# Mixture-of-experts tail of a decoder layer: two fixed tiles per expert, shared half tiles for the rest, and result rows added in HBM

## The chip, the cores and the metric

One core of a Trainium2 chip runs the kernel. The metric is the device time of one execution in microseconds; each time below is the median of several executions unless it is said to be that of the profiled one.

## The reference

A decoder layer in float32 on 2048 tokens (4 x 512) of width 512, cut here to its last part:

```python
x = layernorm(x + attention(x))                      # 16 heads, causal
x = layernorm(x + hashed_ffn(x, token_ids, context)) # one of 4 experts by token id
logits = x @ gate                                    # x is x2 in the kernel; 32 experts
w, idx = top_k(softmax(logits), 4); w = w / w.sum()
for each token and each of its 4 experts e:          # 8192 pairs
    g, u = split(x @ gate_up_proj[e])                # 512 -> 2 x 192
    y += w[e] * ((u * silu(g)) @ down_proj[e])       # 192 -> 512
x = layernorm(x + y)
```

How many pairs an expert gets depends on the data. Counted from the reference on its inputs, the 32 experts get 202 to 315 pairs each: 14 have 256 or fewer, and 18 have between 1 and 59 more than 256, 429 together.

## The kernel before

Four stages follow one another, each ending in a barrier of all engines: attention, the hashed FFN (which leaves x2 in HBM, `x2_rows`), and the three at issue.

**Dispatch** (`stage_dispatch`). VectorE turns the counts of pairs per expert and token tile into a slot for each pair (`slots_of_groups`), with each expert's pairs starting at a new tile of 128, writes a plan (expert of a tile, whether it changed, weight slot, whether the tile is used) and then builds a table of pair numbers and weights by tile and place. The table is a loop over 19 token tiles: VectorE compares (L1475, L1477), GpSimd and ScalarE multiply (L1393, L1409), TensorE adds up in PSUM (L1512). SyncE loads x2 by token meanwhile and, once the plan is made, the first four weight sets. A weight set of one expert is 768 KB up and 384 KB down.

**Experts** (`stage_experts`). A tile is 128 pairs. GpSimd copies an index column and gathers 128 rows of x2 (L1584, L1586), four tiles ahead. TensorE turns the rows (L1683), multiplies by the up weights (L1697, 4 chunks of 384 columns), turns the gated h (L1708) and multiplies by the down weights (L1718, 2 chunks of 512 columns). ScalarE copies from PSUM and computes silu, VectorE multiplies and scales into one of four y buffers (L1664). GpSimd stores the 128 rows of y by an indirect DMA to `y_rows`, one row per pair (L1597); every pair has its own row, so stores need no order among each other. SyncE loads weights four tiles ahead, conditionally: only for a tile whose expert is new. Tiles 0 to 63 run as a head of four and a hardware loop of four tiles a pass (`run_steps`); after that a hardware loop of eight passes asks for each group of four whether it has pairs (L1556, L1558) and skips it if not. On this data 82 tiles are filled and 84 run.

**Finish** (`stage_finish`). For each of 16 token tiles SyncE loads the four y rows of every token (1 MB, L1774), GpSimd adds x2 (L1801), VectorE adds the four parts in two steps (L1832, L1836) and takes mean and variance (L1838, L1840), GpSimd makes the reciprocal root and shift in three small operations (L1808, L1810, L1812), ScalarE norms (L1786) and issues the output store (L1789).

## Time and profile before

| | us |
|---|---|
| median of 3 runs | 1079.69 |
| lowest, highest | 1067.05, 1081.19 |
| the profiled execution | 1066.9 |
| its span, first to last instruction | 1064.8 |
| dispatch, about | 459 to 521 |
| experts, about | 521 to 993 |
| finish | 993.28 to 1064.8 |

The mean granted TensorE clock over the span is 0.907 of full speed. In the rows below, an engine's busy time is that of its own instructions; register, branch, semaphore and DMA-issuing instructions aren't in it. PEld is the weight load of TensorE. The letter q after an engine marks its sequencer. L numbers are lines of the kernel before. An arrow with a name is what ended the idle time before an instruction.

### The profile page before, as it was taken

To read this page: it belongs to the slowest core of one execution; us is meant where nothing else is said; L and a number is where in the kernel's file an instruction comes from. 1 tells how busy PE (TensorE), PEld (TensorE's weight loads), DVE (VectorE), ACT (ScalarE), POOL (GpSimd) and SP (SyncE) were. 2 spreads that over 40 slices of the span, in tenths; PEclk is the share of its full clock that TensorE was granted. 3 is DMA by queue.
4 is the path that set the end of the run, shared out by engine and by line. 5 is a ranking of instruction groups with operands and counts; after the bars stand their busy time and mean duration, and the time that the engine had idled before them with its cause. 6 is when DMAs were issued, how large, how long until landed. Compare 5 with 4: busy or idle time off the path is not lost. (4 is left out here: it accounts for less than half of the span.)

```text
span 1064.8 us, 20462 instructions
## 1 busy us (share of the span) xinstructions
PE 885.3 (83%) x4480; PEld 545.7 (51%) x4481; DVE 457.7 (43%) x1271; ACT 334.9 (31%) x668; POOL 419.4 (39%) x672
## 2 busy tenths in 40 slices
PE   6899999989399999827699999999999999998000
PEld 4555555554178878716455555555555555554000
DVE  5446676774235666669412222222222222221376
ACT  2235555554233333305322222222222222221022
POOL 5100131324224444305534444444444444444487
PEclk9669999996699999957899999999999999999555
DMA  7945667451211212143136554555655655553695
GB/s 224 258 136 140 163 143 192 112 132 42 72 37 60 70 59 69 40 168 89 50 115 188 187 187 144 187 187 187 183 192 187 181 187 195 180 195 98 245 346 198
DMA packets 75761, 160.35 MB, mean 151 GB/s; under 512 B 8208, under 2 KB 28448, under 8 KB 75712
## 3 DMA queue, kind: packets, MB, share of 16 engines
q1 hardware_dynamic: 55616, 99.18, 31.2%
q0 software_dynamic: 16800, 55.06, 16.0%
q10 hardware_dynamic: 3296, 5.51, 1.4%
q8 instruction: 24, 0.39, 0.1%
q14 instruction: 25, 0.20, 0.1%
HBM read 177.68 MB, written 48.89 MB: 213 GB/s over the span
## 5 line engine op out<-in xcount | busy, mean ns | idle before, releaser
L1697 PE MATMUL experts_ps_gu<-up_w,experts_x_t 128*128 x680 | 243.4, 501 | 12.8 <-issue 11.0
L1697 PEld LDWEIGHTS experts_ps_gu<-up_w,experts_x_t 128*128 128x128 f32 x680 | 123.2, 191 | 99.4 <-issue 31.1
L1597 POOL DMA_INDIRECT y_rows<-experts_y,experts_out_index x84 | 83.6, 995 | 192.7 <-DVE experts_y L1664 187.2
L1718 PE MATMUL experts_ps_y<-down_w,experts_h_t 96*128 x336 | 158.1, 593 | 0.0
L956 DVE CUSTOM_DVE_ANT_0 attn_unmasked<-attn_ps_s,attn_later_key 128x512 bf16<-128x512 f32 (+3 forms) x256 | 117.7, 489 | 78.2 <-PE attn_ps_s L1130 77.6
L1658 DVE TENSOR_TENSOR experts_h<-experts_ps_gu,experts_silu 128x192 f32<-128x192 f32 x85 | 30.4, 358 | 243.3 <-ACT experts_silu L1629 243.3
L1664 DVE TENSOR_SCALAR experts_y<-experts_ps_y,pair_weight 128x512 f32<-128x512 f32 x84 | 63.1, 751 | 123.8 <-PE experts_ps_y L1718 123.8
L1586 POOL DMA_INDIRECT experts_rows<-x_rows,experts_index x88 | 87.7, 997 | 62.7 <-POOL experts_index L1584 62.7
L893 ACT ACTIVATE attn_exps<-attn_ps_t 128x1024 f32<-128x1024 f32 (+3 forms) x128 | 88.9, 701 | 63.4 <-PE attn_ps_t L1153 62.3
L1130 PE MATMUL attn_ps_s<-attn_ks,attn_qs 48*128 48x512 f32 (+3 forms) x256 | 91.8, 422 | 9.1 <-DVE attn_maxima L956 7.8
L1629 ACT ACTIVATE experts_silu<-experts_ps_gu 128x192 f32<-128x192 f32 x85 | 28.2, 331 | 220.8 <-PE experts_ps_gu L1697 220.8
L799 POOL TENSOR_TENSOR attn_res<-attn_res,attn_o_norm 128x256 f32<-128x256 f32 x15 | 10.9, 725 | 187.3 <-DVE attn_o_norm L969 187.3
L1130 PEld LDWEIGHTS attn_ps_s<-attn_ks,attn_qs 48*128 48x128 f32 x256 | 45.2, 199 | 71.6 <-DVE attn_maxima L956 53.3
L1718 PEld LDWEIGHTS experts_ps_y<-down_w,experts_h_t 96*128 96x128 f32 x336 | 57.0, 190 | 40.4 <-issue 40.4
L1148 PE MATMUL attn_ps_t<-attn_qs,attn_ks 49*128 49x512 f32 (+3 forms) x256 | 73.2, 386 | 0.8 <-ACT attn_exps L893 0.8
L1635 ACT COPY experts_h_t<-experts_ps_h 96x256 f32<-96x256 f32 x84 | 30.9, 368 | 113.7 <-PE experts_ps_h L1708 113.7
L1683 PEld LDWEIGHTS experts_ps_x<-ident,experts_rows 128*128 128x128 f32 x344 | 43.3, 142 | 33.9 <-issue 15.4
L1683 PE MATMUL experts_ps_x<-ident,experts_rows 128*128 128x128 f32 x344 | 52.1, 274 | 7.0 <-DMA experts_rows<-x_rows,experts_index 7.0
L1622 ACT COPY experts_x_t<-experts_ps_x 128x512 f32<-128x512 f32 x86 | 50.4, 586 | 17.2 <-PE experts_ps_x L1683 10.2
L1153 PE MATMUL attn_ps_t<-attn_earlier_query,attn_key_rows 64*128 64x64 bf16 (+1 forms) x512 | 52.6, 215 | 0.0
L1166 PE MATMUL attn_ps_o<-attn_exps,attn_v_one 128*32 128x128 f32 (+3 forms) x512 | 50.8, 470 | 0.0
L1708 PEld LDWEIGHTS experts_ps_h<-ident,experts_h 128*96 128x96 f32 x168 | 21.3, 127 | 45.6 <-issue 45.0
(261 smaller groups left out, 1378.6 us busy)
## 6 DMA issues: line engine op xcount, KB each, us to landing
up_w<-_L_ffn_gate_up_proj_dram SPq DMA_DIRECT2D x88, 768.0 KB
down_w<-in_L_ffn_down_proj_dram SPq DMA_DIRECT2D x88, 384.0 KB
finish_ys<-y_rows SPq DMA_DIRECT2D x16, 1024.0 KB, 8.3
stack_rows<-attn_split SPq DMA_DIRECT2D x30, 256.0 KB, 3.5
attn_qs<-stack_rows SPq DMA_DIRECT2D x32, 192.0 KB, 4.6
attn_ks<-stack_rows SPq DMA_DIRECT2D x32, 192.0 KB, 5.4
ctx_high<-in_ctx_dram SPq DMA_DIRECT2D x4, 1024.0 KB, 8.1
attn_res<-in_x_dram SPq DMA_DIRECT2D x4, 1024.0 KB, 5.5
```

Of the source, the lines that this page charges most:

```text
L893: a.activation(exps[:, i % 2, 2 * pp:2 * pp + 2, 0:width], ps_t[:, 2 * pp:2 * pp + 2, 0:width], ACT.Exp).then_inc(exp_done, 1)
L956: last = v.tensor_tensor_reduce(out=unmasked[:, a, at:at + width], in0=ps_s[:, a, at:at + width], in1=later_key[:, T - width:T], scale=1.0 ...
L1130: last = pe.matmul(ps_s[:, a, at:at + width], qs[side:side + STACKED, m % 3, pair, i * P:(i + 1) * P], ks[side:side + STACKED, m % 3, pair ...
L1148: pe.matmul(ps_t[:, 2 * pp + a, 0:width], ks[side:side + STACKED + 1, m % 3, pair, i * P:(i + 1) * P], qs[side:side + STACKED + 1, m % 3, ...
L1153: last = pe.matmul(ps_t[:, 2 * pp + a, 0:masked], key_rows[rows, half, :], earlier_query[rows, half, 0:masked], start=False, stop=(half == 1))
L1166: last = pe.matmul(ps_o[32 * h:32 * (h + 1), 0, i * P:T], v_one[:, m % 3, i, at:at + 32], exps[:, i % 2, h, 0:T - i * P], start=(i == 0), ...
L1586: nc.gpsimd.indirect_dma_start(out=rows[:, s.buf, :], out_offset=None, in_=g.x2_rows[0:N_TOK, :], in_offset=bass.IndirectOffsetOnAxis(ap=i ...
L1597: nc.gpsimd.indirect_dma_start(out=g.y_rows, out_offset=bass.IndirectOffsetOnAxis(ap=out_index[:, s.buf:s.buf + 1], axis=0), in_=y[:, s.bu ...
L1664: v.tensor_scalar(y[:, s.buf, :], ps_y[:, s.buf % 2, :], g.pair_weight[:, bass.ds(s.tile, 1)], None, ALU.mult).then_inc(y_scaled, 1)
L1683: last = pe.transpose(ps_x[:, b, c * P:(c + 1) * P], rows[:, s.buf, c * P:(c + 1) * P], g.ident[:])
L1697: last = pe.matmul(ps_gu[:, b, 0:2 * INTER], x_t[:, b, c, :], g.up_w[:, slot, c * 2 * INTER:(c + 1) * 2 * INTER].rearrange("p a n -> p (a ...
L1718: last = pe.matmul(ps_y[:, b, :], h_t[:, c, :], g.down_w[:, slot, c * D:(c + 1) * D].rearrange("p a n -> p (a n)"), start=(c == 0), stop=( ...
```

## The change

Tiles 0 to 63 are fixed: two for each of the 32 experts, written out without a hardware loop and with constants for expert, weight slot (now three) and waits. Pairs beyond 256 of their expert go into shared tiles of two halves of 64, each half with an expert and a weight set of its own, loaded without condition into `rest_up` and `rest_down`. TensorE multiplies the halves as two column groups of the array. A hardware loop of up to 15 groups of four shared tiles asks for each group whether it has pairs.

Result rows no longer have a place per pair. `sum_rows` begins as a copy of x2, and GpSimd adds each tile's rows to their tokens' rows with an accumulating indirect DMA. Rows of one expert are of different tokens, so its tiles may be in flight together; before the next expert's first tile the two tiles before must have landed. A shared tile waits for the tile before it, adds its first half (the other half's rows go to spare rows), waits until that has landed, and adds the second. Empty places go to spare rows as well. PLAN, the number of tiles in the tables, goes from 100 to 128.

The finishing stage loads the sums in four parts of 1 MB, takes the statistics, norms in place (three of four columns on ScalarE, the fourth on VectorE) and stores four parts of 1 MB. It has no additions.

The diff, cut to what decides the order and the amount of work:

```diff
-LEAST_GROUPS = N_TOK * TOP_K // P // GROUP
-MOST_GROUPS = -(-(N_TOK * TOP_K // P + EXPERTS - 1) // GROUP)
-PLAN = (MOST_GROUPS + 1) * GROUP
-WEIGHT_SLOTS = 4
+OWN = 2
+BASE = EXPERTS * OWN
+HALF = P // 2
+LEAST_EXPERTS = TOP_K
+MOST_HALVES = (N_TOK * TOP_K - LEAST_EXPERTS * (OWN * P - HALF + 1)) // HALF
+MOST_GROUPS = -(-MOST_HALVES // (2 * GROUP))
+PLAN = BASE + (MOST_GROUPS + 1) * GROUP
+HALVES = 2 * (PLAN - BASE)
+WEIGHT_SLOTS = 3
...
+def load_expert(sp, g, e):
+    b = e % WEIGHT_SLOTS
+    sp.dma_start(g.up_w[:, b, :].rearrange("p (c f) -> p c f", c=DC),
+                 g.up_dram[e].rearrange("(c p) f -> p c f", p=P)).then_inc(g.weights_in[b], 16)
+    sp.dma_start(g.down_w[:, b, :].rearrange("p (c n) -> p c n", c=IC),
+                 g.down_dram[e].rearrange("(c p) n -> p c n", p=IW)).then_inc(g.weights_in[b], 16)
...
-                sp.wait_ge(plan_made, 1)
-                for t in range(WEIGHT_SLOTS):
-                    load_expert(sp, g, Step(t, t, 0, WEIGHT_SLOTS))
-                sp.wait_ge(x2_in, TOK_TILES // 4 * 16)
+                sp.dma_start(g.sum_rows[0:N_TOK, :].rearrange("(p c) d -> p (c d)", p=P),
+                             g.x2_rows[0:N_TOK, :].rearrange("(p c) d -> p (c d)", p=P)).then_inc(sums_begun, 16)
+                for e in range(WEIGHT_SLOTS):
+                    load_expert(sp, g, e)
+                sp.wait_ge(sums_begun, 16)
...
+                link(v.tensor_scalar(over[:], w.upto[:, :, J - 1], -float(OWN * P), 0.0, ALU.add, ALU.max))
...
+                link(v.tensor_scalar(beyond[:], w.slot[:], float(OWN * P), None, ALU.is_ge))
+                link(v.tensor_tensor(beyond[:], beyond[:], w.first[:].unsqueeze(2).to_broadcast([P, E, J]), ALU.mult))
+                link(v.tensor_tensor(w.slot[:], w.slot[:], own_first[:].unsqueeze(2).to_broadcast([P, E, J]), ALU.add))
+                link(v.tensor_tensor(w.slot[:], w.slot[:], beyond[:], ALU.add))
...
-            run_steps(eng, LEAST_GROUPS * U, U, U, 0, body)
-            with eng.Fori(0, MOST_GROUPS - LEAST_GROUPS) as i:
-                tile, lap = i * U + LEAST_GROUPS * U, i + LEAST_GROUPS
-                has_pairs = eng.value_load(g.plan[0:1, 3, bass.ds(tile, 1)], min_val=0, max_val=1)
+            for t in range(BASE):
+                body(Step(t, t % U, t // U, U))
+            with eng.Fori(0, MOST_GROUPS) as i:
+                tile, lap = i * U + BASE, i + BASE // U
+                has_pairs = eng.value_load(g.half_used[0:1, bass.ds(i * (2 * U), 1)], min_val=0, max_val=1)
                 with eng.If(has_pairs):
                     for u in range(U):
                         body(Step(tile + u, u, lap, U))
...
+                def load_halves(s):
+                    for half in range(2):
+                        expert = sp.value_load(g.half_expert[0:1, bass.ds((s.tile - BASE) * 2 + half, 1)], min_val=0, max_val=EXPERTS - 1)
+                        e = bass.ds(expert, 1)
+                        sp.dma_start(rest_up[:, s.buf, half, :].rearrange("p (c f) -> p c f", c=DC),
+                                     g.up_dram[e, :, :].rearrange("a (c p) f -> p (a c) f", p=P)).then_inc(rest_in[s.buf], 16)
+                        sp.dma_start(rest_down[0:IW, s.buf, half, :].rearrange("p (c n) -> p c n", c=IC),
+                                     g.down_dram[e, :, :].rearrange("a (c p) n -> p (a c) n", p=IW)).then_inc(rest_in[s.buf], 16)
+
                 def load(s):
                     hold(sp, g, y_done, s.tile + 1)
-                    load_expert(sp, g, s.at(U))
+                    e = own(s)
+                    if e is None:
+                        load_halves(s.at(U))
+                    elif s.tile % OWN == OWN - 1:
+                        if e + WEIGHT_SLOTS < EXPERTS:
+                            load_expert(sp, g, e + WEIGHT_SLOTS)
+                        if e >= EXPERTS - 2 * U and e % 2 == 0:
+                            t = BASE + (e - (EXPERTS - 2 * U)) // 2
+                            load_halves(Step(t, t % U, t // U, U))
...
+                def landed(s):
+                    hold(pool, g, stored[s.buf], (s.lap + 1) * 16)
+
+                def add_rows(s, at, done):
+                    nc.gpsimd.indirect_dma_start(
+                        out=g.sum_rows, out_offset=bass.IndirectOffsetOnAxis(ap=at, axis=0),
+                        in_=y[:, s.buf, :], in_offset=None, compute_op=ALU.add,
+                    ).then_inc(done, 16)
+
                 def store(s):
-                    if s.after(U):
-                        hold(pool, g, stored[s.buf], s.lap * 16)
-                    nc.gpsimd.tensor_copy(out_index[:, s.buf:s.buf + 1], g.pair_row[:, bass.ds(s.tile, 1)]).then_inc(out_index_set, 1)
+                    e = own(s)
+                    if e is None:
+                        landed(s.at(-1))
+                        if isinstance(s.buf, int) and s.buf == 0:
+                            landed(s.at(-2))
+                    elif s.tile % OWN == 0 and e > 0:
+                        landed(s.at(-2))
+                        landed(s.at(-1))
+                    at = out_index[:, s.buf:s.buf + 1]
+                    nc.gpsimd.tensor_copy(at, g.pair_row[:, bass.ds(s.tile, 1)]).then_inc(out_index_set, 1)
                     hold(pool, g, out_index_set, s.tile + 1)
                     hold(pool, g, y_scaled, s.tile + 1)
-                    nc.gpsimd.indirect_dma_start(
-                        out=g.y_rows, out_offset=bass.IndirectOffsetOnAxis(ap=out_index[:, s.buf:s.buf + 1], axis=0),
-                        in_=y[:, s.buf, :], in_offset=None,
-                    ).then_inc(stored[s.buf], 16)
+                    if e is not None:
+                        add_rows(s, at, stored[s.buf])
+                    else:
+                        at = second_index[:, s.buf:s.buf + 1]
+                        nc.gpsimd.tensor_copy(at, g.second_row[:, bass.ds(s.tile - BASE, 1)]).then_inc(second_index_set, 1)
+                        hold(pool, g, second_index_set, s.tile - (BASE - 1))
+                        add_rows(s, out_index[:, s.buf:s.buf + 1], half_stored)
+                        hold(pool, g, half_stored, (s.tile - (BASE - 1)) * 16)
+                        add_rows(s, at, stored[s.buf])
...
+                def times_weights(s, out, rows, own_w, rest_w, chunks, width, done):
+                    e = own(s)
+                    for c in range(chunks):
+                        part, first, final = slice(c * width, (c + 1) * width), c == 0, c == chunks - 1
+                        if e is not None:
+                            last = pe.matmul(out, rows[:, c, :], own_w[:, e % WEIGHT_SLOTS, part], start=first, stop=final)
+                            continue
+                        for half in range(2):
+                            of = slice(half * HALF, (half + 1) * HALF)
+                            last = pe.matmul(out[of], rows[:, c, of], rest_w[:, s.buf, half, part], start=first, stop=final,
+                                             tile_position=(0, half * HALF))
+                    last.then_inc(done, 1)
...
+        LAPS, U = 4, TOK_TILES // 4
+        FIRST_V = 3
...
+                for n in range(LAPS):
+                    sp.dma_start(total[:, n], rows_of(g.sum_rows[0:N_TOK, :])[n]).then_inc(rows_in[n], 16)
+                for n in range(LAPS):
+                    sp.wait_ge(out_a, (n + 1) * FIRST_V)
+                    sp.wait_ge(out_v, (n + 1) * (U - FIRST_V))
+                    sp.dma_start(rows_of(g.out_rows)[n], total[:, n]).then_inc(stored, 16)
...
+                averages(0)
+                for n in range(LAPS):
+                    if n + 1 < LAPS:
+                        averages(n + 1)
+                    norm(n)
```

## Rows read from the trace of the kernel before

**Rows 1.** The page: span, and busy time with share of each engine.
```profile
span 1064.8 us, 20462 instructions
PE 885.3 (83%) x4480; PEld 545.7 (51%) x4481; DVE 457.7 (43%) x1271; ACT 334.9 (31%) x668; POOL 419.4 (39%) x672
```

**Rows 2.** Windows: length, busy time by engine, granted clock, DMA share, GB/s.
```profile
540.90:881.00 340.10, 330.91 (x1151) 181.34 (x1150) 70.95 (x128) 82.28 (x192) 153.15 (x256) 1.00 0.58 183
881.00:982.30 101.30, 97.39 (x338) 53.02 (x336) 21.06 (x38) 24.05 (x56) 45.39 (x76) 1.00 0.51 163
```

**Rows 3.** Timeline, GpSimd's stores at L1597: start, length, what, idle before.
```profile
540.91 1.01 POOL L1597 DMA_INDIRECT y_rows<-experts_y,experts_out_index  x1 [11.80 <-DVE experts_y L1664]
...
545.84 1.00 POOL L1597 DMA_INDIRECT y_rows<-experts_y,experts_out_index  x1 [2.24 <-DVE experts_y L1664]
...
550.79 1.00 POOL L1597 DMA_INDIRECT y_rows<-experts_y,experts_out_index  x1 [2.28 <-DVE experts_y L1664]
...
982.32 0.99 POOL L1597 DMA_INDIRECT y_rows<-experts_y,experts_out_index  x1 [2.09 <-DVE experts_y L1664]
```

**Rows 4.** Timeline and window in the dispatch stage.
```profile
470.36 0.79 DVE L89 TENSOR_TENSOR dispatch_moe_slot<-dispatch_moe_slot,dispatch_moe_first 128x608 f32<-128x608 f32 x1
...
481.25 0.35 DVE L1456 TENSOR_TENSOR_SCAN dispatch_changes<-dispatch_ones_t,dispatch_changed 1x100 f32<-1x100 f32 x1
...
498.38 1.06 POOL L1393 TENSOR_TENSOR dispatch_at_tile_row<-dispatch_at_tile,dispatch_pair_up 128x400 f32<-128x400 f32 x1 [0.68 <-DVE dispatch_at_tile L1475]
498.65 1.22 DVE L1475 TENSOR_TENSOR dispatch_at_tile<-count_t,dispatch_tile_of 128x400 f32<-128x400 f32 x1
...
500.40 1.22 DVE L1475 TENSOR_TENSOR dispatch_at_tile<-count_t,dispatch_tile_of 128x400 f32<-128x400 f32 x1
...
521.38 0.18 POOL L1584 COPY experts_index<-pair_token 128x1 int32<-128x1 int32 x1 [4.50 <-POOLq L1373]
...
498.00:503.00 5.00, 4.64 (x24) 3.94 (x24) 5.00 (x7) 3.55 (x12) 3.22 (x3) 1.00 0.00 0
```

**Rows 5.** Source views of the expert stage's stores (first two) and gathers.
```profile
L1597 POOL DMA_INDIRECT y_rows<-experts_y,experts_out_index x84: 994/994/1008, 540.9 to 982.3; - x84
...
DMA to landing us min/median/max: 2.7/3.3/4.8
...
L1586 POOL DMA_INDIRECT experts_rows<-x_rows,experts_index x88: 974/997/1022, 522.1 to 979.0; - x88
...
DMA to landing us min/median/max: 3.2/3.8/6.6
```

**Rows 6.** Timeline, GpSimd's index copy and gathers, in the head and in the loop.
```profile
523.12 0.20 POOL L1584 COPY experts_index<-pair_token 128x1 int32<-128x1 int32 x1
523.59 0.98 POOL L1586 DMA_INDIRECT experts_rows<-x_rows,experts_index  x1 [0.27 <-POOL experts_index L1584]
...
739.02 1.00 POOL L1586 DMA_INDIRECT experts_rows<-x_rows,experts_index  x1 [0.75 <-POOL experts_index L1584]
```

**Rows 7.** The page's costliest groups: attention matmuls in column groups of 32.
```profile
L1166 PE MATMUL attn_ps_o<-attn_exps,attn_v_one 128*32 128x128 f32 (+3 forms) x512 | 50.8, 470 | 0.0
```

**Rows 8.** Finishing stage: page's chain, groups by line, landing times (L1378, L1789).
```profile
POOL finish_ys L1801 2%; POOL finish_rstd L1810 2%; POOL finish_var_eps L1808 1%; DMA finish_ys<-y_rows 1%; POOL finish_shift L1812 0%; DVE finish_parts L1832 0%; ACT finish_normed L1786 0%; DVE finish_stats L1838 0%; DVE finish_total L1836 0%; POOLq L150 0%; SPq L1774 0%; POOLq L148 0%; POOLq L1765 0%; POOLq L1801 0%; DVE finish_mean_var L1840 0%
...
993.28 0.40 SPq L1774
...
L1838 DVE BATCH_NORM_STATS2 finish_stats<-finish_total 128x6 f32<-128x512 f32 x16 | 11.1, 694 | 1.1
L1840 DVE BATCH_NORM_AGGREGATE finish_mean_var<-finish_stats 128x2 f32<-128x6 f32 x16 | 2.9, 182 | 1.1
L1786 ACT ACTIVATE finish_normed<-finish_total,finish_shift,finish_rstd 128x512 f32<-128x512 f32 x16 | 13.0, 812 | 69.5 <-POOL finish_shift L1812 69.5
...
DMA to landing us min/median/max: 5.8/9.1/12.3
...
DMA to landing us min/median/max: 2.0/6.1/6.7
```

**Rows 9.** GpSimd's has_pairs loads from 970 us on; its drain at the stage's end.
```profile
L1558 POOLq TENSOR_LOAD <-plan x3: 288/293/540, 982.5 to 985.1; - x3
...
L1566 POOLq DRAIN  x1: 5459/5459/5459, 987.6 to 987.6; - x1
```

236 lines of the change are left out of this document (97 added, 139 removed).

## The prediction

> **What bounds the kernel now.** I read the page first, then the windows over the expert stage, the timeline at its two ends, the landing times of its indirect DMAs, and the chain of work that ended last.
>
> The page says that TensorE is busy 83% of a span of 1064.8 us [rows 1]. The windows show where: in the expert stage it is busy 330.91 of 340.10 us, at the full granted clock, 2.4 GHz [rows 2]. GpSimd is busy less than half of that, and the DMA engines have a busy share of 0.58. So from 540.9 to 982.3 us, 84 tiles go through in 83 steps of (982.32 - 540.91)/83 = 5.32 us [rows 3], and TensorE sets the step. The first four tiles, which stand outside the hardware loop, have steps of 4.93 and 4.95 us [rows 3].
>
> Then TensorE is idle. The chain that ended last runs through the finishing stage on GpSimd: the x2 addition at L1801 and three small operations at L1808 to L1812 [rows 8]. From the first load at 993.28 us to the end it takes 1064.8 - 993.28 = 71.5 us.
>
> **Dispatch.** The plan part loses eight operations on one partition, about 0.25 us each, and gains four small and three of 608 columns at up to 0.79 us each [rows 4]: net +0.7. The table loop runs 19 times at 500.40 - 498.65 = 1.75 us. GpSimd's 1.06 us on 400 columns becomes 512 columns (PLAN 100 to 128), so 1.36, and VectorE's equality test on the same columns gains about 0.1: +0.4 a pass, +7. The copies after the table add 1.3 (four more operations of some 0.25, the others longer). Sum +9 us, bounds +5 and +12. The earlier weight loads and the copy of x2 gain and cost nothing: DMA is idle from 498 us on and the first gather's index is copied at 521.38 [rows 4]. So tile 0 is stored at 550.
>
> **Fixed tiles.** The reference's own top-4 choices on its inputs give 202 to 315 pairs per expert. Before, that is 82 tiles, run as 21 groups of four. After, it is 64 fixed tiles, and 429 pairs lie beyond 256 of their expert, in 18 halves of 64: three groups, 12 tiles. 76 tiles replace 84. The fixed ones are written out with constants and have no value loads on TensorE, so I take the step of the unrolled head, 4.97 us, bounds 4.93 and 5.32. 64 steps make 318 us; tile 64 is ready to be added at 868.
>
> The adds must not become the bound. GpSimd, per pair of tiles, waits for the last pair to land, copies an index (0.2 and a gap of 0.27), issues (1.0), gathers (1.5), copies and issues again: 3.4 us plus one landing time L of an accumulating DMA, from its issue [rows 5, 6]. Against 9.9 us for two tiles it is hidden as long as L stays below 6.5. If that cover is gone, each us of L above 6.5 costs half a us a tile, 32 us in all.
>
> **L.** No row shows an accumulating DMA. Bound from below: the plain store of the same 256 KB, median 3.3 us (2.7 to 4.8) [rows 5]. From above: a gather and a store of the same rows one after the other, 3.8 + 3.3 = 7.1. I take the middle, 5.2, since it reads and writes HBM but is issued once.
>
> The Trainium skill, "DMA: Bandwidth & Descriptors", section "Issuing engines are not separate DMA queues", says that DMAs from all engines end up on the same 16 DMA engines and interleave. Gathers that land between 3.2 and 6.6 us agree [rows 5]. By this rule the loads of the shared halves lengthen L in just the stage that waits for it; that is the third rival below, 1094 where the sum without it is 1061.5.
>
> **Shared halves.** Each of these 12 tiles has two adds in order: wait for the tile before, copy two indices, issue the first, wait until it landed, issue the second, wait for that before the next tile. Copies of 0.2 with gaps of 0.27 to 0.75 [rows 6] make 1.6 us, and two L: 1.6 + 10.4 = 12.0 us a tile. Queued behind the wait are GpSimd's own later gathers; they are four tiles ahead, so nobody is late at first. What waits is VectorE's scaling (four y buffers), then TensorE. TensorE's own work is shorter. In the attention stage four matmuls on separate column groups sum to 512 x 0.470 = 240 us in 50.8 us of busy time [rows 7], so both halves of a tile should run side by side: about 5.5 us, at worst (one after the other) 9.4. Either is hidden below 12.
>
> Weights are another load: every shared tile takes two experts' sets, 2.36 MB. At the expert stage's 183 GB/s for a share of 0.58 [rows 2], a full share moves 315 GB/s, so 7.5 us, and 0.8 MB of gather and adds makes 10.0, up to 11.7 if the adds' reads count as well. Below 12.0, but near.
>
> Eleven further tiles at 12.0 bring the first add of the last one to 868 + 132 = 1000.0, its second to 1005.3.
>
> **The stage's end.** Before, the last store is issued at 982.32 and the finishing stage begins at 993.28, 10.96 us later. Three iterations without pairs are skipped in it, at (985.1 - 982.5)/2 = 1.3 us each on GpSimd, and a drain of GpSimd of 5.46 us ends it [rows 9]. After, 15 - 3 = 12 iterations are skipped, nine more: +11.7. The drain can run down during the skips; between 0 and 5.5 of it saved, I take 2.5. So 20.2 us: the finishing stage begins at 1025.5.
>
> **Finishing stage.** It only loads, norms and stores. Four back-to-back loads of 1 MB of this shape landed after 5.8 (first) and 12.3 (last) [rows 8]. VectorE needs per quarter 4 x 0.69 (statistics), 4 x 0.18 and three small ones, about 4.6 us; ScalarE 3 x 0.81. First load 5.8, four quarters with the last norm on ScalarE behind them to 28.4, the last store and its landing 7, from the output stores' 6.1 for a quarter of the size [rows 8]: 36 us, bounds 30 and 40. It saves 35.5.
>
> **Sum.** 550 + 318 + 132 + 5.3 + 20.2 + 36 = 1061.5 us against a span of 1064.8: -3.3 us. The profiled execution took 1066.9, so 1063.6 (2.1 above the span). The median of the runs shown is 12.8 above it, 1079.69, with the others at 1067.05 and 1081.19; on that footing, a span plus 14.9, I predict 1076. The gains (35.5 in finishing, 8 tiles and 22 us of shorter steps) are given back by 12 tiles that cost 12 us instead of 5.3, and by the skips. Each us of L moves the sum by 23.
>
> **Rivals.** (1) Slower: L is near its upper bound. From L = 6.3 on, the sum passes 1086, the two-per-cent mark. At 7.1 the shared tiles cost 15.8 us and the fixed ones 0.3 more each: 1061.5 + 44 + 19 = 1124, as a median 1139. For it speaks that the read and the write of the same rows follow each other; against it, that a store moves its bytes in a small part of its 3.3 us.
> (2) Faster: the add is hardly longer than a store, L below 4.4. At 3.75 the sum is 1061.5 - 33 = 1028, median 1043; the DMA engines' 10 us a tile bar much more. For it: the quickest stores land in 2.7 us [rows 5].
> (3) Slower by the weight loads: L would be as above, but the halves' loads fill the engines and every add looks like a gather in collision, 6.6 us; 14.8 us a tile and a sum of 1094. For it: 10.0 us of full share in 12.0 is 0.83, where now it is 0.58. Against it: the loads come in bursts of 7.5 us in 12.
> (4) The column halves don't run side by side and switching the array costs time: up to 9.4 us and more a tile, hidden unless L is below 4. It takes the gain away from (2) alone.
>
> **Chances.** Forecast, L from 4.4 to 6.3: 0.38. Rival 2: 0.25. Rival 1: 0.25. Rival 3: 0.12. Rival 4 alters only the second. A measurement of this kernel can tell about two per cent. So faster 0.25, same 0.38, slower 0.37. The range has to reach into both sides: 1040 to 1140; the forecast alone spans 1058 to 1101.
>
> **What would show it.** The landing time of the accumulating DMAs in fixed and in shared tiles (5.2; above 6.5 the fixed ones wait); the step of the fixed tiles (4.97); 76 tiles; the step of the last twelve (12.0), with GpSimd and then VectorE waiting for landings, not for TensorE; 12 skips at 1.3 us; a finishing stage of 36 us; tile 0 stored at 550. The prediction falls if L lies outside 4.4 to 6.3, if the fixed step stays at 5.3 (+22 us), or if the shared tiles wait for weights.

## The result, and the profile after

| | median us | lowest to highest | executions |
|---|---|---|---|
| kernel before | 1074.24 | 1067.05 to 1081.19 | 5 |
| changed kernel | 1136.10 | 1130.24 to 1152.07 | 5 |

The ratio is 1.0591, 95% interval [1.0528, 1.0654]: slower by some 62 us. The prediction said 1076, about the same.

The first profile of the changed kernel is of a disturbed execution (1152.07 us), so the rows below are of a second execution of the same kernel (1129.32 us, span 1127.6). Line numbers are those of the changed kernel.

The page, span and busy time (beside [rows 1]):

```profile
span 1127.6 us, 15921 instructions
...
PE 888.7 (79%) x4488; PEld 524.1 (46%) x4489; DVE 423.5 (38%) x1236; ACT 321.9 (29%) x640; POOL 421.5 (37%) x604
```

TensorE has the same busy time as before, 888.7 against 885.3 us; the span is 62.8 longer. So no compute engine works more: somebody waits. The windows show where. From the first add to 850 us (fixed tiles), and then the shared tiles up to the last add, with the same columns as [rows 2]:

```profile
545.60:850.00 304.40, 287.86 (x1013) 158.38 (x1012) 62.45 (x113) 72.31 (x169) 168.39 (x223) 0.98 0.83 220
...
903.40:1080.50 177.10, 91.46 (x298) 30.80 (x294) 11.30 (x21) 12.54 (x30) 54.12 (x67) 0.64 0.81 206
```

In the fixed tiles TensorE is idle for 16.5 of 304.4 us. In the shared tiles it is busy half of the time, at a granted clock of 0.64, and the DMA engines aren't full either (0.81). Two things that are both not full, in a stretch that takes 177.1 us where 137.3 were forecast, point to an order in which one waits for the other. GpSimd's waits in the shared tiles (who waited, for what, us in total, times, longest):

```profile
POOL sum_rows L1638 <- DMA sum_rows<-experts_y,experts_out_index: 50.8, 11, 8.6
POOL experts_out_index L1654 <- DMA sum_rows<-experts_y,experts_second_index: 39.4, 9, 6.1
```

These are the two ordered waits of a shared tile: the second add for the first, the next tile for the second. In the fixed tiles only one wait of the kind is left, at the first tile of an expert:

```profile
POOL experts_out_index L1654 <- DMA sum_rows<-experts_y,experts_out_index: 113.6, 31, 6.5
```

The source view of the adds (L1638), cut to 545 to 850 us, then to 930 to 1081 us, beside [rows 5]:

```profile
L1638 POOL DMA_INDIRECT sum_rows<-experts_y,experts_out_index x56: 1582/1602/1655, 545.6 to 842.2; - x56
...
DMA to landing us min/median/max: 4.7/6.9/10.2
...
L1638 POOL DMA_INDIRECT sum_rows<-experts_y,experts_second_index x11: 1566/1566/1567, 934.1 to 1080.5; - x11
L1638 POOL DMA_INDIRECT sum_rows<-experts_y,experts_out_index x10: 1595/1595/1595, 944.4 to 1075.3; - x10
...
DMA to landing us min/median/max: 4.4/4.9/8.8
```

An add takes GpSimd 1.60 us to issue, where a store took 0.99, and lands after 6.9 us in the fixed tiles. The median of the shared ones hides two kinds: separated, the first adds of these 11 tiles have a median of 4.65 and the second adds of 7.59.

One pair of fixed tiles on GpSimd, and the weight loads that SyncE issues in the same stretch, both from the timeline:

```profile
631.18 1.60 POOL L1638 DMA_INDIRECT sum_rows<-experts_y,experts_out_index  x1 [0.56 <-POOL experts_out_index L1654]
...
633.26 1.01 POOL L1628 DMA_INDIRECT experts_rows<-x_rows,experts_index  x1 [0.27 <-POOL experts_index L1626]
...
634.75 1.60 POOL L1638 DMA_INDIRECT sum_rows<-experts_y,experts_out_index  x1 [0.28 <-POOL experts_out_index L1654]
...
641.76 0.18 POOL L1654 COPY experts_out_index<-pair_row 128x1 int32<-128x1 int32 x1 [3.93 <-DMA sum_rows<-experts_y,experts_out_index]
642.51 1.60 POOL L1638 DMA_INDIRECT sum_rows<-experts_y,experts_out_index  x1 [0.56 <-POOL experts_out_index L1654]
...
631.53 0.37 SPq L1311 DMA_DIRECT2D up_w<-_L_ffn_gate_up_proj_dram  x1
631.95 0.51 SPq L1313 DMA_DIRECT2D down_w<-in_L_ffn_down_proj_dram  x1
```

From the first add of the pair to its second are 634.75 - 631.18 = 3.57 us, from there to the landing 7.01, and to the next add 0.75: 11.3 us for two tiles, where TensorE needs 9.9. The 1.18 MB of weights leave SyncE 0.35 us after the first add, so they move beside both. In tiles 4 to 47 the up load starts between 0.6 us before and 0.5 us after the pair's first add.

A step and a half of shared tiles, in order of time (GpSimd, SyncE, TensorE):

```profile
1005.20 1.59 POOL L1638 DMA_INDIRECT sum_rows<-experts_y,experts_out_index  x1 [0.74 <-POOL experts_second_index L1662]
...
1010.53 1.57 POOL L1638 DMA_INDIRECT sum_rows<-experts_y,experts_second_index  x1 [3.73 <-DMA sum_rows<-experts_y,experts_out_index]
1010.61 0.39 SPq L1598 DMA_DIRECT2D experts_rest_up<-_L_ffn_gate_up_proj_dram  x1
...
1012.96 0.52 SPq L1600 DMA_DIRECT2D ctx_low<-in_L_ffn_down_proj_dram  x1
1013.09 1.04 POOL L1628 DMA_INDIRECT experts_rows<-x_rows,experts_index  x1 [0.79 <-POOL experts_index L1626]
...
1018.34 0.18 POOL L1654 COPY experts_out_index<-pair_row 128x1 int32 x1 [4.20 <-DMA sum_rows<-experts_y,experts_second_index]
...
1019.65 1.59 POOL L1638 DMA_INDIRECT sum_rows<-experts_y,experts_out_index  x1 [0.74 <-POOL experts_second_index L1662]
...
1019.94 1.09 PE L1749 MATMUL experts_ps_x<-ident,experts_rows 128*128 128x128 f32 x4 [6.37 <-issue]
...
1020.96 3.68 PE L1762 MATMUL experts_ps_y<-ctx_low,experts_h_t 96*64 96x512 f32 x8
...
1024.92 1.57 POOL L1638 DMA_INDIRECT sum_rows<-experts_y,experts_second_index  x1 [3.68 <-DMA sum_rows<-experts_y,experts_out_index]
...
1025.55 0.38 SPq L1598 DMA_DIRECT2D experts_rest_up<-_L_ffn_gate_up_proj_dram  x1
```

Read it as a ring. The first add is alone and lands in 4.6 us. The second starts at the moment (0.08 us apart) at which SyncE asks for 2.36 MB of halves, and its landing is seen 7.8 us later. The gather is queued behind it on GpSimd, moves beside the same loads and lands at 1019.85, and TensorE waits for it: its first work after 6.37 idle us is the turning of rows at 1019.94. TensorE then ends its down matmuls at 1024.64, and that end is what SyncE's next loads wait for; they go out at 1025.55, again beside a second add. The step is 14.5 us. The meeting repeats: in the eight shared tiles 66 to 73 the first load starts between 0.8 us before and 0.8 us after the second add. In the last two tiles no loads go out, and the second adds land in 4.9 and 4.4.

The stage's end: GpSimd's last loads of has_pairs, and the drain of GpSimd (source views of two lines), beside [rows 9]:

```profile
L1578 POOLq TENSOR_LOAD <-half_used x15: 287/292/689, 896.0 to 1094.0; - x15
...
L1590 POOLq DRAIN  x1: 3822/3822/3822, 1096.4 to 1096.4; - x1
```

The finishing stage, beside [rows 8] (the landing times are those of the four loads):

```profile
1100.51 2.04 SPq L1836 DMA_DIRECT2D finish_total<-sum_rows  x4
1105.64 2.47 DVE L1864 BATCH_NORM_STATS2 finish_stats<-finish_total 128x6 f32<-128x512 f32 x4 [50.56 <-DMA finish_total<-sum_rows]
...
1118.58 4.34 ACT L1848 ACTIVATE finish_total<-finish_total,finish_shift,finish_rstd 128x512 f32<-128x512 f32 x6 [1.28 <-DVE finish_shift L1873]
...
DMA to landing us min/median/max: 5.1/8.2/11.2
```

**Where the time went.** Executions differ by up to 26 us in when their dispatch stage starts (457 to 483 us over the runs below, with the same code ahead of it; the mean granted clock of the first 450 us was 0.93 in the earliest and 0.85 in the latest), so parts are counted from SyncE's first DMA of the dispatch stage: 459.3 before, 457.1 after.

| part, us | before | forecast | changed |
|---|---|---|---|
| dispatch, to the first store or add | 81.6 | 90.7 | 88.5 |
| first 64 tiles | 340.7 | 318 | 357.8 |
| from there to the last store or add | 100.7 | 137.3 | 177.1 |
| to the finishing stage | 11.0 | 20.2 | 20.0 |
| finishing stage | 71.5 | 36 | 27.1 |
| sum | 605.5 | 602.2 | 670.5 |

The finishing stage gives back 44.4 us. The fixed tiles cost 17.1 more instead of 22.7 less, and the rest 76.4 more.

### The profile page after: what moved, and what is told of

The parts are those of the page before. It is cut to its first block and busy times, and to the rows that moved or that the text cites. A ratio compares the mean times of both kernels' runs of the same rounds, so it can differ in the third digit from the quotient of the medians.

```text
span 1150.3 us, 15921 instructions
## 1 busy us (share of the span) xinstructions
PE 903.7 (79%) x4488; PEld 532.8 (46%) x4489; DVE 425.1 (37%) x1236; ACT 322.3 (28%) x640; POOL 420.5 (37%) x604
## 5 line engine op out<-in xcount | busy, mean ns | idle before, releaser
L1758 PE MATMUL experts_ps_gu<-up_w,experts_x_t 128*128 128x384 f32 x512 | 179.3, 494 | 0.8 <-ACT experts_x_t L1688 0.8
L962 DVE CUSTOM_DVE_ANT_0 attn_unmasked<-attn_ps_s,attn_later_key 128x512 bf16<-128x512 f32 (+3 forms) x256 | 117.8, 488 | 90.7 <-PE attn_ps_s L1136 90.4
L1730 DVE TENSOR_SCALAR experts_y<-experts_ps_y,pair_weight 128x512 f32<-128x512 f32 x76 | 57.1, 751 | 232.9 <-PE experts_ps_y L1758 122.1
L1638 POOL DMA_INDIRECT sum_rows<-experts_y,experts_out_index x76 | 121.6, 1600 | 49.4 <-POOL experts_out_index L1654 26.2
L1758 PE MATMUL experts_ps_y<-down_w,experts_h_t 96*128 96x512 f32 x256 | 125.7, 615 | 0.0
L1758 PEld LDWEIGHTS experts_ps_gu<-up_w,experts_x_t 128*128 128x128 f32 x512 | 94.3, 194 | 53.7 <-issue 4.3
L1136 PE MATMUL attn_ps_s<-attn_ks,attn_qs 48*128 48x512 f32 (+3 forms) x256 | 98.0, 452 | 8.0 <-DVE attn_maxima L962 6.8
L1628 POOL DMA_INDIRECT experts_rows<-x_rows,experts_index x80 | 80.9, 1011 | 28.2 <-POOL experts_index L1626 28.2
L1136 PEld LDWEIGHTS attn_ps_s<-attn_ks,attn_qs 48*128 48x128 f32 x256 | 48.4, 215 | 75.1 <-DVE attn_maxima L962 50.6
L1654 POOL COPY experts_out_index<-pair_row 128x1 int32<-128x1 int32 (+1 forms) x76 | 14.3, 188 | 176.0 <-DMA sum_rows<-experts_y,experts_out_index 117.7
L1626 POOL COPY experts_index<-pair_token 128x1 int32<-128x1 int32 (+1 forms) x80 | 58.3, 729 | 5.7 <-POOLq L1370 5.7
L1758 PEld LDWEIGHTS experts_ps_y<-down_w,experts_h_t 96*128 96x128 f32 x256 | 45.0, 196 | 32.4 <-issue 32.4
```

The lines of the kernel that those rows point to most:

```text
L962: last = v.tensor_tensor_reduce(out=unmasked[:, a, at:at + width], in0=ps_s[:, a, at:at + width], in1=later_key[:, T - width:T], scale=1.0 ...
L1136: last = pe.matmul(ps_s[:, a, at:at + width], qs[side:side + STACKED, m % 3, pair, i * P:(i + 1) * P], ks[side:side + STACKED, m % 3, pair ...
L1626: nc.gpsimd.tensor_copy(index[:, s.buf:s.buf + 1], g.pair_token[:, bass.ds(s.tile, 1)]).then_inc(index_set, 1)
L1628: nc.gpsimd.indirect_dma_start(out=rows[:, s.buf, :], out_offset=None, in_=g.x2_rows[0:N_TOK, :], in_offset=bass.IndirectOffsetOnAxis(ap=i ...
L1638: nc.gpsimd.indirect_dma_start(out=g.sum_rows, out_offset=bass.IndirectOffsetOnAxis(ap=at, axis=0), in_=y[:, s.buf, :], in_offset=None, co ...
L1730: v.tensor_scalar(y[:, s.buf, :], ps_y[:, s.buf % 2, :], g.pair_weight[:, bass.ds(s.tile, 1)], None, ALU.mult).then_inc(y_scaled, 1)
```

## The experiments

The theory after the result: the adds land late because weight loads of the same moment share the DMA engines with them, and their order turns each us of landing into a us of the kernel. The rivals: an accumulating DMA is slow by itself; the order costs little and the new tiles are the cost; TensorE's column halves don't run side by side. In the table, "fixed" is tile 0's add to tile 64's, "shared" from there to the last add, "sum" from the dispatch's start to the end; L is the median landing time from issue, of adds in fixed tiles, and of first and second adds in shared ones from the second shared tile on.

| kernel | fixed | shared | finish | sum | L fixed | L first, second |
|---|---|---|---|---|---|---|
| before | 340.7 | 100.7 | 71.5 | 605.5 | 3.4 | |
| rerun | 357.8 | 177.1 | 27.1 | 670.5 | 6.9 | 4.7, 7.6 |
| plain | 329.7 | 166.6 | 27.1 | 633.7 | 5.7 | 8.9, 2.9 |
| nowait | 328.1 | 118.8 | 26.9 | 586.2 | 6.9 | 8.9, 8.4 |
| lightload | 357.7 | 135.4 | 27.3 | 628.7 | 6.7 | 4.7, 4.7 |
| tilesonly | 323.9 | 106.2 | 71.2 | 614.4 | 6.2 | 8.0 |
| early | 358.9 | 176.1 | 27.1 | 670.3 | 7.0 | 6.2, 5.8 |
| twosums | 331.1 | 143.9 | 38.9 | 622.1 | 7.5 | 9.7, 9.2 |
| twoearly | 333.3 | 138.4 | 38.6 | 618.5 | 7.5 | 9.2, 8.6 |
| nolast | 358.6 | 172.8 | 27.1 | 665.7 | 7.1 | 4.8, 6.2 |
| twolast | 330.6 | 126.1 | 39.1 | 604.2 | 7.7 | 8.9, 7.8 |
| lightfixed | 332.2 | 184.3 | 27.0 | 651.7 | 4.9 | 4.8, 8.3 |
| earlyfixed | 380.6 | 182.3 | 27.2 | 698.2 | 5.7 | 4.8, 8.3 |

Each line is one profiled execution. How far they repeat is told by the parts that a run's change leaves alone: the fixed part is 357.7, 358.9 and 358.6 in lightload, early and nolast against 357.8, but the shared part is 184.3 and 182.3 in lightfixed and earlyfixed against 177.1. A difference of up to 7 us in the shared part is thus not read as an effect.

**The same kernel again.**

> The changed kernel as it is, for a profile beside the runs below and a second ratio. Expected of every theory: ratio to the kernel before about 1.06; accumulating DMAs land 4.7 us after their issue when no weights are in flight and 6 to 9 us when they are; a GpSimd issue of 1.6 us each.

Median 1136.8 us (four executions, 1126.02 to 1147.81) against 1067.59 of the kernel before. The profile above is of the one that took 1129.32.

**Stores in place of adds.**

```diff
-                        in_=y[:, s.buf, :], in_offset=None, compute_op=ALU.add,
+                        in_=y[:, s.buf, :], in_offset=None,
```

> The indirect DMAs write instead of adding (the additions are left out); all waits stay. Theory (the ordered chain of adds on GpSimd is the bound, and the adding itself makes each link long): issue falls from 1.6 to 1.0 us, landing to about 3.3 us free and 4.5 us beside weight loads, fixed tiles step at 4.97 us instead of 5.72, shared tiles at about 10 instead of 15.3; about 100 us less, some 1030 us. Rival A (the 16 DMA engines are full of weight loads, whatever the adds do): shared tiles stay at 14 us or more, at most 50 us less. Rival B (TensorE sets the shared tiles' step with its column halves): shared tiles unchanged.

1102.63 us. The source view of the stores for the first 58 fixed tiles, then for the shared ones:

```profile
L1638 POOL DMA_INDIRECT sum_rows<-experts_y,experts_out_index x58: 997/997/1012, 556.3 to 849.4; - x58
...
DMA to landing us min/median/max: 2.7/5.8/9.0
...
DMA to landing us min/median/max: 2.7/5.1/10.4
```

GpSimd's issue goes back to 0.997 us, and the first 24 pairs of fixed tiles nearly to TensorE's pace, 10.05 us each against 9.9. But the shared part falls only from 177.1 to 166.6: an operation that lands in 2.7 to 2.9 us beside no loads still has steps of 13.8. The sum is 36.8 us less and not some 100, so the theory as it was put missed, and the numbers are those of rival A. The timeline says why:

```profile
985.75 0.97 POOL L1638 DMA_INDIRECT sum_rows<-experts_y,experts_second_index  x1 [9.03 <-DMA sum_rows<-experts_y,experts_out_index]
...
986.89 0.39 SPq L1598 DMA_DIRECT2D experts_rest_up<-_L_ffn_gate_up_proj_dram  x1
...
990.18 1.00 POOL L1638 DMA_INDIRECT sum_rows<-experts_y,experts_out_index  x1 [0.76 <-POOL experts_second_index L1662]
...
1000.10 0.97 POOL L1638 DMA_INDIRECT sum_rows<-experts_y,experts_second_index  x1 [8.92 <-DMA sum_rows<-experts_y,experts_out_index]
```

The second store lands at once, so the next tile's first store now falls into the loads and waits 8.92 us. At least one of the two meets them in ten of the twelve tiles; in tile 67 and in the last one both land after 2.7 to 3.7. "Slow by itself" is thus a small part of the shared stage.

**No order.** Every tile and half adds into spare rows of its own, so no add waits for one of another tile; the additions to the tokens' rows are left out.

```diff
-                        landed(s.at(-1))
...
-                    if e is not None:
-                        add_rows(s, at, stored[s.buf])
-                    else:
-
+                    add_rows(s, at, stored[s.buf])
+                    if e is None:
...
-                        add_rows(s, out_index[:, s.buf:s.buf + 1], half_stored)
-                        hold(pool, g, half_stored, (s.tile - (BASE - 1)) * 16)
                         add_rows(s, at, stored[s.buf])
```

> Adds stay, but each tile and each half adds into spare rows of its own, so that no order is needed, and the waits for earlier adds are gone (adding to the tokens' rows is left out). Theory (order is what makes the landing time count): fixed tiles at 4.97 to 5.1 us though each add still takes as long, shared tiles at 8 to 10 us, set by GpSimd's issues or the weight loads; about 100 us less, some 1030 us. Rival A (DMA engines full): shared tiles stay at 14 us or more. Rival C (the 1.6 us issue on GpSimd is what costs, not the waits): fixed tiles stay near 5.7 us.

1066.79 us. The adds land no sooner (6.9, 8.9, 8.4), but nobody waits for one before issuing the next: 29.7 us less in the fixed tiles and 58.3 in the shared ones. The order is what makes the landing time cost. A mean shared step of 10.6 us also rules out rival A, by which it would stay at 14. From the dispatch's start on, this kernel is 19.3 us shorter than the one before. The next limit is the DMA engines, with a share of 1.05 and 1.08, which I read as full. The windows are of the last 16 fixed tiles, where the shared halves of the first tiles are loaded ahead, and of shared tiles:

```profile
806.00:896.00 90.00, 82.93 (x314) 44.44 (x315) 17.73 (x32) 20.57 (x48) 48.30 (x64) 0.98 1.05 268
...
930.00:1010.00 80.00, 53.73 (x216) 21.11 (x214) 7.76 (x14) 9.25 (x22) 33.88 (x42) 0.81 1.08 277
```

The first 24 pairs take 9.92 us each, TensorE's pace, but these eight take 11.2. So 10.1 of the 39.8 us by which the fixed tiles missed the forecast do not hang on the order.

**Hardly any weights for the shared tiles.** The loads inside the loop are cut to a sliver of 64 columns, so their products are of wrong weights.

```diff
+                        if not isinstance(s.tile, int):
+                            up_to, up_from = up_to[:, 0:1, 0:64], up_from[:, 0:1, 0:64]
+                            down_to, down_from = down_to[:, 0:1, 0:64], down_from[:, 0:1, 0:64]
```

> The weight loads that shared tiles issue themselves are cut to a sliver (64 columns of one chunk each), so that those tiles use the wrong weights; the first four shared tiles' loads and everything else stay. Theory (the second add of each tile lands in 8.2 us instead of 4.7 because the weight load is issued at the same moment): the second add lands in about 4.8 us, shared tiles step at about 12 us instead of 15.3, 35 to 40 us less, some 1095 us. If the landing time is the adding's own whatever else is in flight: unchanged. If weights, not adds, are awaited: more than 60 us less.

1103.72 us. The source view of its adds from 960 us on:

```profile
L1643 POOL DMA_INDIRECT sum_rows<-experts_y,experts_second_index x9: 1566/1566/1567, 960.1 to 1054.7; - x9
...
DMA to landing us min/median/max: 4.4/4.7/5.2
```

Both adds land in 4.7 us, the step is 11.8 (2 x 4.7 and 2.4 of copies and gaps), and 41.7 of the shared part's 177.1 us are gone. The forecast had 12.0, with two misses that cancel: L is 4.7 and not 5.2, and copies and gaps are 2.4 and not 1.6. The loads' own bytes make the difference.

**The new tiles alone**, with one row per pair, unordered stores and the finishing stage of before.

```diff
-                        in_=y[:, s.buf, :], in_offset=None, compute_op=ALU.add,
+                        out=g.y_rows, out_offset=bass.IndirectOffsetOnAxis(ap=out_index[:, s.buf:s.buf + 1], axis=0),
+                        in_=y[:, s.buf, :], in_offset=None,
```

> One part alone: fixed tiles and shared halves as changed, but result rows stored pair by pair and the finishing stage of the kernel before. Theory (the shared tiles are slow in themselves: gathers queue behind 2.36 MB of weights and the next weights are only asked for once the gathered rows are used): fixed tiles at about 5.0 us, shared tiles at 11 to 14 us, then 20 and 71.5 us at the end: from the start of dispatch some 640 us against 605 before and 670 changed, so slower than before by 3 per cent with no accumulating DMA in it. Rival (only the ordered adds cost; without them the tiles are a gain): shared tiles at 8 us or less and 590 us, faster than before.

1098.76 us in a single execution whose dispatch began at 482.6; from there on 614.4 us, 8.9 more than before. The fixed tiles save 16.8, the table costs 6.5, the longer end of the stage 14.0, the last 12 tiles 5.5 more than 20 before. The 11 shared steps are 9.7 us on average, between the theory's 11 to 14 and the rival's 8, and the whole came midway between the two. So in this execution the new tiles gain nothing by themselves, and adding in order costs 104.8 in the two parts on top of them, for a finishing stage that is 44.1 shorter and an end of the experts' stage that is 5.0 shorter.

**Loads at another moment.** The up weights of a shared tile are asked for after its up matmuls, not after its down matmuls.

```diff
                     if e is None:
-                        load_halves(s.at(U))
+                        hold(sp, g, gu_done, s.tile + 2)
+                        load_halves(s.at(U + 1), down=False)
+                        hold(sp, g, y_done, s.tile + 1)
+                        load_halves(s.at(U), up=False)
+                        return
```

> The changed kernel, with the up weights of a shared tile asked for as soon as their buffer has been used by the up matmuls, not after the down matmuls; the same bytes. Theory (weight loads, the gather and the second add all start at one moment in each round and queue behind one another): second adds land sooner, near 6 us instead of 8, the shared step falls from 14.8 to 12 to 13.5 us, 15 to 30 us less. Rival (bytes alone matter, DMA engines at 0.79 of their time): no change within 5 us.

1131.76 us, sum 670.3 against 670.5: no gain, where the theory had 15 to 30 us. The second adds fall from 7.6 to 5.8, the first rise from 4.7 to 6.2. What one no longer meets the other does.

**Two sum arrays.** Experts alternate between two arrays, first halves go to one and second halves to the other; the finishing stage loads both and adds them. Now an expert waits for the one before the last, and the two halves don't wait for each other. Everything is computed.

```diff
-g.sum_rows = nc.dram_tensor("sum_rows", (N_TOK + PLAN * P, D), F32).ap()
+g.sum_rows = nc.dram_tensor("sum_rows", (2 * OFF, D), F32).ap()
...
-                    elif s.tile % OWN == 0 and e > 0:
-                        landed(s.at(-2))
-                        landed(s.at(-1))
+                    if e is not None and s.tile % OWN == 0 and e > 1:
+                        landed(s.at(-4))
+                        landed(s.at(-3))
...
+                    v.tensor_tensor(total[:, n], total[:, n], other[:, n], ALU.add).then_inc(summed, 1)
```

> Two arrays of sums: tiles of odd experts and second halves add into the second, which begins at zero, and the finishing stage adds the two. An expert's tiles then wait for those two experts back, and both halves' adds are in flight together. All of the computation is done. Theory (order times landing time is what the change pays): fixed tiles at 4.97 to 5.1 us (40 us less), shared tiles at about 11 us, the full DMA engines' rate (40 us less), finishing 13 us longer: about 70 us less than the changed kernel, ratio to before 0.99. Rival (GpSimd's longer issue is the cost): less than 30 us.

1088.77 us, ratio to before 1.0135 [1.0035, 1.0235]. The landing times are longer than in the changed kernel (7.5; 9.7 and 9.2), and yet the fixed part is 26.7 us shorter and the shared one 33.2; the finishing stage pays 11.8. The sum is 48.4 less and not 70: a shared step is still 12.9 and not 11, since the next tile waits for this one.

**Both of them.**

> Both: two arrays of sums and the early up weights. Theory: DMA engines are then the bound of the shared tiles, 10 to 11 us, so 0 to 10 us less than with two arrays alone; ratio to before 0.98.

1078.84 us, ratio 1.0034 [0.9969, 1.0099], where 0.98 was expected. With both adds of a tile in flight, the step is 12.4 us and the DMA engines are full (a share of 1.08 from 900 to 1000 us).

**Without the loads that nothing uses.** The 18 halves fill nine tiles; three of the twelve are empty, and the last group asks for four more.

```diff
-                    if e is None:
+                    if e is None and s.buf == 0:
                         load_halves(s.at(U))
+                    elif e is None:
+                        with sp.If(next_used(s)):
+                            load_halves(s.at(U))
```

> Only the shared weight loads that nothing uses are left out: in the last of the three groups of shared tiles, three of its four tiles ask for no further halves; the fourth load stays, since the up matmuls of the following tile run one step ahead. Everything that the result needs is computed. Theory (an add or a gather lands late because the halves' loads of the same moment fill the DMA engines): the last three shared steps fall from 14.5 us towards the 11.8 us that the kernel with cut loads had, so the shared part (tile 64's add to the last add) goes from 177.1 us to about 169 and the total from the dispatch's start from 670 to about 662; median about 1128 us against 1137 with all loads. Rival (the order of the adds alone sets these steps, or the three are empty tiles whose landings are not the ones that wait): the shared part stays within 2 us of 177.

1124.13 us, ratio 1.0454 [1.0339, 1.0569]. The last four steps take 11.9, 12.2, 11.5 and 11.8 us, where the rerun has 14.7, 14.6, 14.3 and 12.0: 8.2 us less, as expected. The seven steps ahead of them, which the edit doesn't touch, were 3.7 us longer in this execution, so the shared part shows only 4.3, which alone would be too little to read.

**The same with two arrays and early loads.**

> The version with two sum arrays and up weights asked for early, with the loads that nothing uses left out of the last group as well (three of its four tiles ask for none). Theory: the last three shared steps fall from 12.4 us to 10 or 11, so the shared part goes from 138.4 to about 133 us, the total from the dispatch's start from 618.5 to about 613, and the median to about 1073 us against about 1069 of the kernel before: it comes near the kernel before and does not beat it. Rival (with two arrays these steps are set by the loads' own time on full DMA engines): three loads less free three times 2.36 MB at some 280 GB/s, 8.4 us each, of which up to 25 us in all would go, which would put it at 1055 us, faster than before.

1073.18 us (12 executions) against 1076.34, ratio 1.0007 [0.9956, 1.0058]. The last three steps take 8.6, 8.4 and 8.5 us and the shared part 126.1. The forecast of this run was 133; the rival's 25 us (full engines give back all that is not loaded) came half true, 12.3. This is the best version found: it ties with the kernel before and doesn't beat it.

**What makes L 6.9 in the fixed tiles.** The experts' own loads are cut to a sliver.

```diff
-                            load_expert(sp, g, e + WEIGHT_SLOTS)
+                            load_expert(sp, g, e + WEIGHT_SLOTS, 64)
```

> Of the experts' own weights, those that are loaded inside the stage (from expert 3 on) are cut to a sliver of 64 columns, so the products of these experts are wrong; nothing else is changed. It tells what makes an add in the fixed tiles land after 6.9 us where 4.7 was seen beside no loads. Theory (the weight loads of the same moment): the landing time of the fixed tiles' adds falls to about 4.8, a pair of tiles costs 3.6 + 0.7 + 4.8 = 9.1 us of GpSimd's chain, under TensorE's 9.9, so the first 24 pairs take 9.9 each (238 us instead of 250), and the eight pairs beside the prefetch of the halves fall from 13.2 to about 11; tile 0's add to tile 64's takes about 325 us instead of 358. Rival (two adds and a gather in flight at once slow each other): L stays near 6.9 and the part stays at 350 or more.

1124.6 us. The source view of the first 58 adds:

```profile
L1639 POOL DMA_INDIRECT sum_rows<-experts_y,experts_out_index x58: 1582/1602/1655, 559.4 to 849.5; - x58
...
DMA to landing us min/median/max: 4.6/4.9/9.5
```

L is 4.9 with two adds and two gathers in flight, and the first 24 pairs take 238.8 us, 9.95 each, TensorE's pace. The eight pairs beside the halves' prefetch still take 11.7. Fixed: 332.2 instead of 357.8 (325 was expected), so 25.6 us of it come from the experts' loads.

**And the other moment for these loads.**

```diff
+                    if e is not None and s.tile % OWN == 0 and e + WEIGHT_SLOTS < EXPERTS:
+                        hold(sp, g, gu_done, s.tile + 2)
+                        load_expert(sp, g, e + WEIGHT_SLOTS, down=False)
                     hold(sp, g, y_done, s.tile + 1)
```

> The up weights of the next expert in a slot are asked for as soon as the last up matmuls that read the slot are done, one tile before the down weights, instead of both at the end of the expert; everything is computed. Theory (the moment of the loads decides, since the next pair waits for the odd tile's add): the load's larger half moves beside the even tile's add, which has a tile's time to spare, the odd tiles' adds land in about 5 us instead of 5.8 or more, and the first 24 pairs go from 10.4 to about 10.0 us each, 64 tiles from 358 to about 347 us; median about 1127 us. Rival (the bytes decide, wherever they are): the even adds land later by as much as the odd ones gain, and the 64 tiles stay within 4 us of 358.

1157.24 us, a miss on both counts: 380.6 us, slower by 22.8. From its timeline:

```profile
699.60 1.60 POOL L1643 DMA_INDIRECT sum_rows<-experts_y,experts_out_index  x1 [0.56 <-POOL experts_out_index L1659]
...
702.13 0.37 SPq L1312 DMA_DIRECT2D up_w<-_L_ffn_gate_up_proj_dram  x1
...
703.16 1.60 POOL L1643 DMA_INDIRECT sum_rows<-experts_y,experts_out_index  x1 [0.28 <-POOL experts_out_index L1659]
...
711.38 0.18 POOL L1659 COPY experts_out_index<-pair_row 128x1 int32<-128x1 int32 x1 [5.14 <-DMA sum_rows<-experts_y,experts_out_index]
```

I had placed the up load beside the pair's first add. But the load, which hangs on TensorE, goes out 1.0 us before the second add, the one that the next pair waits for; in tiles 4 to 47 it goes out between 2.5 us before and 2.3 us after that add, where the rerun has it 3.1 to 4.2 before. That TensorE's progress itself shifts with the adds that it waits for is my reading of this; no run isolates it. Of the adds of tiles 4 to 46 the second ones land after 7.5 us instead of 5.8, the first ones after 5.1 instead of 7.5. The moment matters, and I placed it wrongly from a trace in which something else set the pace.

## Why the prediction was wrong

**The step that failed** is the size of L, "I take the middle, 5.2": it was bounded by landings of the stage before, and the new kernel's own weight loads make it 6.9 in the fixed tiles and 7.6 for the second adds of the shared ones. With it fail the two claims that rest on it.

- *Fixed tiles, "hidden as long as L stays below 6.5".* L was 6.9. GpSimd's own part of a pair was 4.3 us, not 3.4: 0.6 of that is the issue, 1.60 us and not 1.0, which I took from the stores. So the cover ended at 5.6 (9.9 - 4.3). Up to tile 46 the second adds of the pairs, on which the next pair waits, had a median of 5.8, and the first 24 pairs took 10.5 us each; beside the halves' prefetch (tiles 48 to 63, L 8.5) a pair took 13.2. The 64 tiles took 357.8, not 318: 39.8 of the miss. Some 29.7 of it are the waits for adds, as the run without order shows; the other 10.1 are the prefetch on full DMA engines, which the sum put at nothing. With light loads L was 4.9 and the 24 pairs ran at TensorE's pace, as the forecast had it.
- *Shared tiles, "1.6 + 10.4 = 12.0".* Lone adds land in 4.7, and with 2.4 us of copies and gaps in place of 1.6 two of them make 11.8, as the run with light loads shows. With the loads the second add takes 7.6: 14.5 a step, 22.8 us too much in nine steps. The first two steps take 21.2 and 19.9, another 17.1: six loads of a half's weights start there between 898.0 and 916.1 us, and landings are 9.4, 9.5 and 8.8. With light loads these two steps take 12.0 each. Together 39.8 us.

Rival 3 (weight loads lengthen each add) is the mechanism, given 0.12 and 14.8 us a tile: measured 14.5 from the third step on, 15.6 over all eleven. But I applied it to shared tiles alone. Its argument against itself, loads in bursts of 7.5 in 12 us, was the error: the burst isn't spread over the step, it hangs on TensorE's end and that on the gather behind the second add, so it meets the second add of each of the eight tiles 66 to 73. Rival 1 (an add slow by itself, L 7.1) has the fixed tiles late as well, by 19 us, and its median of 1139 is close to the 1136.1 measured. That is luck: alone, an add lands in 4.7, and the parts are 39.8 and 39.8 and not 44 and 19, with the finishing stage 8.9 shorter. The measured time also lies inside the stated 1040 to 1140, but that range was made to reach into all the rivals, and what was forecast was no change.

The rule of the Trainium skill that stood with rival 3, "DMA: Bandwidth & Descriptors", section "Issuing engines are not separate DMA queues", that DMAs from all engines share the same 16 DMA engines, is borne out: GpSimd's add lands after 4.7 us alone and after 7.6 beside SyncE's loads.

"They are four tiles ahead, so nobody is late at first" was wrong as well. It is just the gather queued behind the second add for which TensorE waits, 6.37 us in the step shown.

**What held.** Dispatch plus 6.9 (forecast 9, bounds 5 and 12). 76 tiles. The stage's end 20.0 (20.2), with 12 skips at (1094.0 - 1080.5)/12 = 1.1 us and 5.46 - 3.82 = 1.6 us of the drain saved; the forecast had 1.3 and 2.5, so its two misses partly cancel. DMA time of a shared tile 10.0 to 11.7 at full share: 11.6 a step without order from tile 67 on, but with a full share of 277 GB/s and not 315. Column halves side by side: the down matmuls of both take 3.68 us in the step shown, at a granted clock of 0.50 (1.2 GHz), where those of one whole tile took 1.88 in the kernel before at 1.00 (2.4 GHz), so two halves cost no more than one whole tile would. A timeline row of the kernel before, and the window of the step shown:

```profile
744.11 1.88 PE L1718 MATMUL experts_ps_y<-down_w,experts_h_t 96*128 x4
...
1020.90:1024.70 3.80, 3.80 (x10) 0.90 (x10) 0.00 (x0) 0.59 (x1) 0.34 (x1) 0.50 0.55 79
```

**The finishing stage** took 27.1, not 36, below the bound of 30. The last norm ended at 1118.58 + 4.34 = 1122.9, 22.4 us after the first load's issue and not 28.4, since the load landed after 5.1 and the quarters followed every 3.5 us and not 4.6 (a statistics pass of four took 2.47). The last store then took 4.7 us to the end and not 7. This error hid 8.9 us of the other two.

In sum: -2.2 (dispatch), -2.2 (an earlier start of the stage), +39.8, +39.8, -0.2, -8.9 is +66.1, from 1061.5 to 1127.6.

## What to carry to other kernels

Before an unordered store is made an ordered read-modify-write, price it as a chain, by its landing time beside the loads of the same stage and not by that of a quiet row; with the order loosened (two arrays) or gone (rows of their own) the same adds land as late or later and cost far less. Draw the ring of who releases the loads: where a load hangs on an engine that waits for the chain, it can meet the same link of the chain each time, and moving it elsewhere moved the delay here, twice. Where an average DMA share leaves room (0.83 here), a chain may still see a full one.

## What the runs showed of the hardware

- An accumulating indirect DMA of 128 rows of 2 KB takes GpSimd 1.60 us to issue, 0.995 without the accumulation. It lands 4.6 to 4.9 us after its issue beside no large loads (a plain one: 2.7 to 2.9) and mostly 7 to 9.5 beside weight loads, and a plain one then takes 6 to 9 too: the loads' part is larger than the addition's.
- In the finishing stage the four loads of 1 MB, issued together, landed within 11.2 us.
- TensorE, which waits for half of the shared part, has a mean granted clock of 0.64 there; in the shared window of the kernel without order, where it was busy for 53.73 of 80 us, it was 0.81.
- In the kernel without order, a DMA share of 1.05 to 1.08 went with 268 to 277 GB/s.
